# A mixture-of-experts sandwich: the second expert product in two half-wide column tiles of the array

**Profiler page.** The page is one execution under the profiler, slowest core; times in us unless marked ns, Lnnn a source line. Parts: engine busy times, 40 slices in busy tenths (PEclk is TensorE's granted clock), DMA queues, the critical chain, the costliest instruction groups (busy, mean ns, idle before and its releaser), DMA issues.

```text
span 290.4 us, 8180 instructions
## 1 busy us (share of the span) xinstructions
PE 256.8 (88%) x2842; PEld 237.0 (82%) x2842; DVE 130.5 (45%) x603; ACT 131.3 (45%) x289; POOL 133.4 (46%) x165
## 2 busy tenths in 40 slices
PE   4699898899999999999999999999999999999000
PEld 4136898899978999799988999799999999999000
DVE  4658955546341279125762179224551141142420
ACT  4435663265457363654656353653653343332000
POOL 7365073556473540756146550755156530550550
PEclk9999999999999999999999999999999999999655
DMA  6995089842471227322292225422292384222220
GB/s 213 345 309 173 0 137 233 167 133 74 111 183 55 56 75 130 110 83 66 62 184 75 67 73 113 128 66 77 61 200 85 82 166 127 75 75 75 90 72 9
DMA packets 61787, 33.48 MB, mean 115 GB/s; under 512 B 33267, under 2 KB 57652, under 8 KB 61750
## 3 DMA queue, kind: packets, MB, share of 16 engines
q1 hardware_dynamic: 56454, 22.47, 32.1%
q0 software_dynamic: 4096, 8.40, 10.1%
q10 hardware_dynamic: 1200, 2.10, 2.2%
HBM read 10.54 MB, written 15.07 MB: 88 GB/s over the span
## 4 chain that ended last, share of the span: by engine, by line
PE 61%; DVE 11%; issue 8%; POOL 8%; DMA 6%; ACT 3%; POOLq 1%; SPq 0%; ACTq 0%
PE bank L1161 26%; PE bank L1140 6%; PE bank L1142 6%; PE bank L1141 6%; POOL back L528 5%; PE bank L1094 4%; DMA back<-y_rows,slot_i 3%; PE bank L1186 3%; DMA wqkv_top<-in_L_attn_Wqkv 3%; ACT w_raw L622 1%; PE bank L1067 1%; PE bank L1207 1%; PE bank L1201 1%; PE bank L1192 1%; PE bank L1199 1%
## 5 line engine op out<-in xcount | busy, mean ns | idle before, releaser
L1161 PE MATMUL bank<-w_s,h_s 128*128 128x128 f32 (+1 forms) x960 | 133.2, 282 | 2.7 <-DVE y_sb L874 2.6
L1161 PEld LDWEIGHTS bank<-w_s,h_s 128*128 128x128 f32 x960 | 116.9, 192 | 5.2 <-issue 4.6
L610 ACT ACTIVATE h_s<-bank 128x512 f32<-128x512 f32 x120 | 71.2, 593 | 77.9 <-PE bank L1142 74.2
L515 POOL DMA_INDIRECT x_rows<-x_s,slot_i x64 | 64.1, 1001 | 77.8 <-issue 69.5
L528 POOL DMA_INDIRECT back<-y_rows,slot_i x64 | 60.9, 952 | 68.0 <-issue 39.1
L1140 PE MATMUL bank<-xT,w_s 128*128 128x128 f16 x480 | 86.8, 219 | 0.1
L1142 PE MATMUL bank<-xT,w_s 128*128 128x128 f16 x480 | 86.8, 219 | 0.0
L1141 PE MATMUL bank<-xT,w_s 128*128 128x128 f16 x480 | 86.8, 219 | 0.0
L1140 PEld LDWEIGHTS bank<-xT,w_s 128*128 128x128 f16 (+1 forms) x480 | 47.8, 100 | 2.2 <-issue 1.2
L1141 PEld LDWEIGHTS bank<-xT,w_s 128*128 128x128 f16 (+1 forms) x480 | 46.9, 98 | 2.0 <-issue 1.3
L1142 PEld LDWEIGHTS bank<-xT,w_s 128*128 128x128 f16 (+1 forms) x480 | 46.9, 98 | 0.0
(11 more groups left out here) (126 smaller groups left out, 233.1 us busy)
## 6 DMA issues: line engine op xcount, KB each, us to landing
y_rows<-y_sb SPq DMA_DIRECT2D x56, 128.0 KB, 1.9
w_raw<-in_L_ffn_W ACTq DMA_DIRECT2D x2, 1024.0 KB, 7.5
w_s<-in_L_ffn_W SPq DMA_DIRECT2D x8, 256.0 KB, 5.3
x_rows<-nought SPq DMA_DIRECT2D x2, 960.0 KB, 8.6
res<-in_L_attn_x SPq DMA_DIRECT2D x4, 256.0 KB, 7.4
x_rows<-x_s,slot_i POOLq DMA_INDIRECT x64, 2.3
back<-y_rows,slot_i POOLq DMA_INDIRECT x64, 2.5
out<-res SPq DMA_DIRECT2D x3, 256.0 KB, 2.2
```

What stands on the lines that cost most here:

```text
L515: g.indirect_dma_start(x_rows[u % ROOMS], bass.IndirectOffsetOnAxis(ap=slot_i[:, l, c, t:t + 1], axis=0), x_s[:, t, :, :].rearrange("p h d ...
L610: s.activation(h_s[:, q % 3, :], up_ps[q % 3][:, :], ACT.Relu).then_inc(e_hi, 1)
L1161: r = mm(o[:, 0:D], h_s[:, q % 3, c * P:(c + 1) * P], w2_s[c][:, bass.ds(e, D)], start=(c == 0), stop=(u > 0 and j < E and c == CH - 1), s ...
```

**Starting point.**

- median of 2 runs: 290.4 us (290.05 to 290.76)
- profiled execution, its span: 290.4 us
- PE (TensorE matmul) busy: 256.8 us, 88%
- PEld (weight load) busy: 237.0 us, 82%
- VectorE, ScalarE, GpSimd busy: 130.5, 131.3, 133.4 us
- share of PE in the chain that ended last: 61%, of it 26% the second product

**Computes.**

```python
x = x + 0.5 * ffn(layernorm(x), ...)
x = x + attn(layernorm(x), ...)
x = x + 0.5 * ffn(layernorm(x), ...)

def ffn(x, W_router, b_router, W1, b1, W2, b2):      # 8 experts, 128 -> 512 -> 128
    logits = flat_x @ W_router + b_router
    top_vals, top_idx = jax.lax.top_k(logits, 2)
    # softmax over the two chosen logits gives router_weights
    for e in range(8):
        h = jax.nn.relu(flat_x @ W1[e] + b1[e])
        y = h @ W2[e] + b2[e]
        final_output += y * (router_weights[:, e] * mask_e)[:, None]
```

**Change tried.** The second product of the own tiles from the second unit on is issued as two matmuls for each chunk. One has rows 0 to 63 of the tile as its 64 stationary columns and writes partitions 0 to 63 of the bank, the other has rows 64 to 127 and writes partitions 64 to 127. All other products, the order of the work, and the waits stay as they are.

```diff
                 o = down_ps[q % 2]
-                for c in range(CH):
-                    r = mm(o[:, 0:D], h_s[:, q % 3, c * P:(c + 1) * P], w2_s[c][:, bass.ds(e, D)], start=(c == 0),
-                           stop=(u > 0 and j < E and c == CH - 1), skip_group_check=True)
+                half = P // 2
+                if u and j < E:
+                    for c in range(CH):
+                        for k in range(2):
+                            r = mm(o[k * half:(k + 1) * half, 0:D], h_s[:, q % 3, c * P + k * half:c * P + (k + 1) * half],
+                                   w2_s[c][:, e:e + D], start=(c == 0), stop=(c == CH - 1), skip_group_check=True)
+                else:
+                    for c in range(CH):
+                        r = mm(o[:, 0:D], h_s[:, q % 3, c * P:(c + 1) * P], w2_s[c][:, bass.ds(e, D)], start=(c == 0),
+                               stop=False, skip_group_check=True)
                 if u and j < E:
 
                     r.then_inc(e_down, 1)
```

**After the run.** New time over old: 1.031, so slower.

| | before | after |
|---|---|---|
| median | 290.4 us | 299.13 us (299.06 to 299.21) |
| ratio | | 1.031, 95% interval 1.026 to 1.036 |
| span of the profiled execution | 290.4 us | 297.4 us |
| PE busy | 256.8 us, 2842 records | 266.6 us, 3290 records |

The kernel became 8.7 us slower. Between the two profiled executions the difference is 7.0 us, because the one of before lost time ahead of the change. In the folding of w1 (the 16 float32 passes of L1094) it spent 12.4 us where the one of after spent 10.6, and its first product came 2.1 us later. In its first unit, whose products the change leaves alone, TensorE waited once for 1.7 us. From the first product of the second unit to the start of the last matmul, before took 209.56 us and after 220.43: 10.9 us more.

The account below looks back on a forecast made before the run. TensorE was taken to set the time from the second unit on. 290.4 us, plus 6.2 for one more pass per own tile and 15.7 for turns of tile shape, gave 312.3; predicted 312 us, between 296 and 345.

Parts of the forecast that it names:

- nothing shortens: Second product of the own tiles: each pass becomes two over 64 weight columns, each still streaming all 128 columns of w2.
- the halves overlap: Second product of the own tiles: the two halves of each pass run at the same time, offset by one pass.
- Halves that run one after the other: Alternative case in the second product: 8 more passes a tile add 50 us in place of 6.2, about 356 us.
- the offset of one pass, 6.2 us: Second product: with overlapping halves a tile pays about one more pass of 0.11 us, 56 x 0.11 = 6.2 us.
- all 2.6 us of TensorE's waits for VectorE: All waiting ahead of the second product comes to 2.6 us, so its losses or gains reach the end almost in full.
- The turn itself, 0.28 us: Around each own tile's second product: array into another tile shape and back, two turns some 0.28 us, 15.7 us over 56.

**Why the direction was right and the size was not.**

The forecast was 312 us with a sum of 290.4 + 6.2 (one additional pass for each own tile, since the halves would overlap with an offset of one pass) + 15.7 (turns of the array into another tile shape and back, 56 x 0.28 us). Measured were 299.13 us: slower, inside the range of 296 to 345, but 8.7 us instead of 21.9.

**Main cause of the 8.7 us: the turn into column tiles and back, once for each of 56 own tiles.** In the trace of after a way in and out costs about 0.25 us: no weights are loaded ahead across it, the first pair of passes starts 0.09 us late, the second 0.05 us, and the next full-width products 0.11 us. Net of what the old order paid at the same spot, one own tile follows the next after 1.80 us in place of 1.62, and 56 x 0.18 = 10.1 us. With chunks 0 and 1 left full-width, so half of the column tiles but as many turns, the kernel was no faster (302.4 us, 1.86 us a tile against 1.80); with chunks 0 and 2 left full-width, as many column tiles as that but twice the turns, it took 319.9 us (2.21 us a tile). With two own tiles behind each other, and half the turns, the split cost 4.0 us against the same order without it.

**Right: nothing shortens.** Each half streams all 128 columns of w2, and a 64-column pass takes 279 ns in the trace where a full one takes 283. Eight pairs step by 0.108 us, eight full passes by 0.111. The split buys 56 x 8 x 0.003 = 1.3 us at best.

**Right: the halves overlap.** Halves that run one after the other, which would have given about 356 us, did not come. Sixteen passes start within 0.81 us, in pairs. The order in the program matters all the same: with all chunks of rows 0 to 63 ahead of those of rows 64 to 127 the kernel took 323.7 us.

**Wrong: the offset of one pass, 6.2 us.** The forecast let the other half's first pass come one pass late and had no row for it. The trace has both halves' first passes at 229.52 us, within 0.01 us of each other, and a single step of 0.108 us for each pair from the second on. This term is zero. With the halves one behind the other, up to six passes were in flight where one stream has three, about three passes' time was saved, and so passes of the second half ran beside the last ones of the first.

**Wrong by omission: what the old order already paid.** In before, the second full-width float32 pass behind a float16 product starts 0.165 us behind the first, where the later ones follow after 0.112, so that eight passes take 0.95 us in the chain and not 0.89. The late second step of the column tiles, part of the 0.25 us, only takes its place: 56 x 0.06 = 3.4 us must be taken off. That the longer weight load (191 ns against 99 for float16) causes it was not tested. The forecast also took all 2.6 us of TensorE's waits for VectorE as time of the changed units. Of these, 1.7 us were one wait in the first unit, behind a load that came late in the profiled execution of before. The 0.9 us in the changed units fell to at most 0.3, so 0.6 us come off.

**The turn itself, 0.28 us, was sized almost rightly, and partly by luck.** It was read from the folding of w1, between a 128-row and a 64-row tile, and a turn to 64 columns between float16 products measured 0.25 us, 1.7 us less over 56 tiles. In the middle of a float32 product the same turn measured 0.35 us, so the price depends on its neighbours. The sum put right is 290.4 + 56 x 0.25 - 3.4 - 1.3 - 0.6 = 299.1 us, or, straight from the steps of the chain, 290.4 + 56 x 0.18 - 0.6 = 299.9 us, beside 299.13 measured. Such agreement is closer than the runs allow: the kernel before took between 287.6 and 291.9 us in ten timed runs, and in the traces the changed units took 10.9 us longer, some 1.4 us more than 56 x 0.18 - 0.6. That remainder was not followed.

The Trainium skill, "TensorEngine Tiling (Array Packing)", section Key Properties, says that changing the tiling mode drains the engine and that tiles load and multiply in parallel. The trace agrees with both: 0.21 us instead of 0.11 between the last pair and the next full-width product, and sixteen passes in 1.02 us where eight took 0.95.

**What to carry to other kernels.**

Splitting a product that already fills the array's 128 columns does no less streaming; here it ran at the same pace, and each change of tile shape and back cost 0.25 us between float16 products and 0.35 us inside a float32 product, so count the changes, not the column tiles. When a cost is read from another place in the trace, take off what the old order paid at the same spot: 0.06 of the 0.25 us were there before. When a total of waits is read from a trace, look where in the run they lie: 1.7 of 2.6 us lay in a unit that the change left alone. Where column tiles are used, alternate the halves in the program; the same halves given one behind the other took 0.49 us more a tile.

**What the runs showed of the hardware that was not expected.**

- Passes of two column tiles start together although each chunk's float32 product has two passes and the program gives one half's product ahead of the other's: both start within 0.01 us, and the pairs follow 0.108 us apart. Given as eight passes and eight passes, the two streams overlapped by about three passes (1.51 us in the chain).
- A weight load of 64 float32 columns took 136 ns against 191 ns for 128, yet the pairs kept almost the pace of full passes (0.108 us against 0.111).
- A turn from full-width float32 passes into column tiles and back, in the middle of a product, cost 0.35 us, more than the 0.25 us between float16 and column tiles. Part of that lies in the full-width float32 passes behind it, two of which took 0.42 us against 0.28 ahead of it.
- Issuing two own tiles' second products in a row shortened the steady step (3.18 us against 3.24) and still made the whole 3.7 us slower. The traces put the loss in the tiles whose expert is read at run time, 0.9 us a unit, and in one such tile TensorE's sequencer was only 0.09 us ahead of a product (0.57 us in before); why it fell back stays open.
